# Loading order at the start of a layer-norm, attention and LoRA kernel: token halves, weight slots, small constants

### What does this kernel compute?

```python
xn = layernorm(x)                                 # mean and variance over the 4096 features
q = einsum('bse,edh->bsdh', xn, Wq) + bq          # Wq (4096, 128, 32)
k = einsum('bse,edh->bsdh', xn, Wk) + bk          # Wk (4096, 128, 8)
v = einsum('bse,edh->bsdh', xn, Wv) + bv
k, v = repeat(k, 4, -1), repeat(v, 4, -1)
scores = einsum('bsdh,bseh->bsde', q, k) / sqrt(128)
attn = einsum('bsde,bseh->bsdh', softmax(scores), v)
y = einsum('bsd,od->bso', xn, weight) + bias      # weight (4096, 4096)
lora = einsum('bsr,bor->bso', einsum('bsd,brd->bsr', xn, A), Bw)   # rank 16, adapter by batch
x = x + attn.reshape(x.shape) + y + where(use_lora, lora, 0)
```

### What was edited?

Each token tile is loaded in two halves, the left one by SyncE's queue and the right one by ScalarE's, with a semaphore for each half and buffer; ScalarE requests the next right half itself. The queue of weight slots issues slot 1 when tile 0 has landed, slots 2 and 3 when the slot before has landed, slot 4 behind tile 5, slot 5 behind tile 7, and LoRA's weights after slots 6 and 7. VectorE's work on the small constants moves from behind tile 0 to behind tile 4, and ScalarE's store of the summed Q bias from behind tile 1 to behind tile 5.

```diff
         @block.sync
-            sy.dma_start(out=xt[0][:, 0:2048], in_=x_in[0:P, 0:2048]).then_inc(s_x[0], 16)
-            for tt in range(1, NT):
+            for tt in range(NT):
                 if tt >= 3:
                     sy.wait_ge(s_nD, tt - 2)
-                    sy.wait_ge(s_nA, tt - 2)
-                sy.dma_start(out=xt[tt % 3][:], in_=x_in[tt * P:(tt + 1) * P, :]).then_inc(s_x[tt % 3], 16)
+                sy.dma_start(out=xt[tt % 3][:, 0:2048],
+                             in_=x_in[tt * P:(tt + 1) * P, 0:2048]).then_inc(s_xl[tt % 3], 16)
...
         @block.gpsimd
             for s in range(4):
+                if s == 1:
+                    g.wait_ge(s_xl[0], 16)
+                    g.wait_ge(s_xr[0], 16)
+                elif s >= 2:
+                    g.wait_ge(s_w[s - 1], 16)
                 g.dma_start(out=ring[s][:], in_=wall[s]).then_inc(s_w[s], 16)
+            g.wait_ge(s_xl[2], 32)
+            g.wait_ge(s_xr[2], 32)
+            g.dma_start(out=ring[4][:], in_=wall[4]).then_inc(s_w[4], 16)
+            g.wait_ge(s_xl[1], 48)
+            g.wait_ge(s_xr[1], 48)
+            g.dma_start(out=ring[5][:], in_=wall[5]).then_inc(s_w[5], 16)
+            for s in range(2, 4):
+                g.wait_ge(s_tr, 32)
+                g.dma_start(out=ring[4 + s][:], in_=wall[4 + s]).then_inc(s_w[4 + s], 16)
             g.dma_start(out=aall[:], in_=ah_d).then_inc(s_ab, 16)
             g.dma_start(out=brow[0:64, :], in_=bh_d).then_inc(s_ab, 16)
             g.dma_start(out=brow[64:128, :], in_=bh_d).then_inc(s_ab, 16)
-            for s in range(4):
-                if s == 2:
-                    g.wait_ge(s_tr, 32)
-                g.dma_start(out=ring[4 + s][:], in_=wall[4 + s]).then_inc(s_w[4 + s], 16)
...
         @block.scalar
-            a.dma_start(out=xt[0][:, 2048:4096], in_=x_in[0:P, 2048:4096]).then_inc(s_x0b, 16)
+            for tt in range(3):
+                a.dma_start(out=xt[tt][:, 2048:4096],
+                            in_=x_in[tt * P:(tt + 1) * P, 2048:4096]).then_inc(s_xr[tt], 16)
...
             for tt in range(NT):
...
+                a.wait_ge(s_xr[tt % 3], 16 * (tt // 3 + 1))
                 a.wait_ge(s_nmr, tt + 1)
...
                              bias=rst[tt % 2][:, 1:2], scale=rst[tt % 2][:, 0:1]).then_inc(s_nA, 1)
+                if tt + 3 < NT:
+                    a.wait_ge(s_nA, tt + 1)
+                    a.dma_start(out=xt[tt % 3][:, 2048:4096],
+                                in_=x_in[(tt + 3) * P:(tt + 4) * P, 2048:4096]).then_inc(s_xr[tt % 3], 16)
...
-                if tt == 1:
+                if tt == 5:
                     a.wait_ge(s_bqs, 1)
                     a.dma_start(out=scr_b.rearrange("j d -> d j"), in_=bqs[:],
                                 allow_slow_non_contiguous=True).then_inc(s_bqst, 16)
...
         @block.vector
             for tt in range(NT):
-                v.wait_ge(s_x[tt % 3], 16 * (tt // 3 + 1))
+                v.wait_ge(s_xl[tt % 3], 16 * (tt // 3 + 1))
                 for c in range(8):
-                    if tt == 0 and c == 4:
-                        v.wait_ge(s_x0b, 16)
+                    if c == 4:
+                        v.wait_ge(s_xr[tt % 3], 16 * (tt // 3 + 1))
...
-                if tt == 0:
+                if tt == 4:
 
                     v.wait_ge(s_small, 96)
                     v.reduce_sum(bqs[:], bq[:].rearrange("p (j r) -> p j r", r=4), axis=AX).then_inc(s_bqs, 1)
```

More of the change, by code:

```diff
@@ L167, in bank @@
             return sc[:, 512 * i:512 * (i + 1)] if i < 4 else hi[i - 4][:]
-        s_x = [sem(f"x{i}") for i in range(3)]
-        s_x0b = sem("x0b")
+        s_xl = [sem(f"xl{i}") for i in range(3)]
+        s_xr = [sem(f"xr{i}") for i in range(3)]
         s_w = [sem(f"wl{i}") for i in range(8)]
@@ L550, in _ @@
             for tt in range(NT):
-                a.wait_ge(s_x[tt % 3], 16 * (tt // 3 + 1))
-                if tt == 0:
-                    a.wait_ge(s_x0b, 16)
                 if tt == 0:
```

### What does the profiler show before the change?

How to read it: one execution, slowest core, us unless ns; L and a number is a source line. 1 busy time by engine, 2 the same in 40 slices (tenths; PEclk the granted TensorE clock), 3 DMA queues, 4 the chain that set the end, 5 groups by cost and what they waited for, 6 DMA issues and landing times.

```text
span 1109.2 us, 15074 instructions; the slowest of 8 cores (1098.6 to 1109.2 us)
## 1 busy us (share of the span) xinstructions
PE 941.8 (85%) x5768; PEld 416.6 (38%) x5768; DVE 534.0 (48%) x731; ACT 213.0 (19%) x137; POOL 27.8 (3%) x56
## 2 busy tenths in 40 slices
PE   1317989799996993899999999999998889997586
PEld 1104544344442441344444444444433334443232
DVE  2036542353355433502567767676776686322233
ACT  2015630013100330000002232232222223230000
POOL 2000010000000000000000000000000000000000
PEclk9658999999998997899999999999999999999889
DMA  9989679979999799802566465464777684647766
GB/s 244 223 142 129 200 203 205 266 248 258 269 317 336 220 262 302 287 26 67 122 154 147 121 127 145 104 154 110 158 203 187 160 209 111 143 99 197 206 201 208
DMA packets 89638, 207.13 MB, mean 187 GB/s; under 512 B 41824, under 2 KB 45920, under 8 KB 73952
## 3 DMA queue, kind: packets, MB, share of 16 engines
q1 hardware_dynamic: 74688, 146.82, 41.7%
q0 software_dynamic: 7360, 51.94, 27.4%
q10 hardware_dynamic: 7520, 7.41, 3.0%
HBM read 225.57 MB, written 32.51 MB: 233 GB/s over the span
## 4 chain that ended last, share of the span: by engine, by line
PE 44%; DMA 30%; DVE 12%; issue 8%; another core or an unknown queue 5%; ACT 1%; SPq 1%; DVEq 0%; ACTq 0%
PE pb L428 26%; DMA stage<-wq 18%; DMA jb<-xr 5%; DMA jb<-scr_y 4%; PE pb L371 3%; PE sc L371 3%; PE pb L362 3%; PE pb L525 2%; DVE bst L643 2%; DVE mbuf L796 2%; PE sc L510 2%; DVE jb L714 2%; PE sc L488 2%; DVE w L692 1%
## 5 line engine op out<-in xcount | busy, mean ns | idle before, releaser
L428 PE MATMUL pb<-xnT,w 128*128 128x512 bf16 x2048 | 482.1, 386 | 47.6 <-DVE jb L714 47.6
L428 PEld LDWEIGHTS pb<-xnT,w 128*128 128x128 bf16 x2048 | 192.1, 99 | 284.1 <-issue 80.9
L610 ACT ACTIVATE ex<-sc 128x2048 bf16<-128x2048 f32 x64 | 120.1, 1877 | 461.8 <-PE sc L514 457.6
L796 DVE TENSOR_REDUCE mbuf<-sc 128x16 bf16<-128x2048 f32 x64 | 146.3, 2286 | 88.0 <-PE sc L488 88.0
L678 DVE TENSOR_TENSOR stage<-stage 128x1024 f32<-128x1024 f32 x64 | 78.0, 1223 | 149.1 <-DMA stage<-wq 149.1
L371 PE MATMUL sc<-w,xnT 128*128 128x512 bf16 x384 | 85.8, 379 | 1.7 <-DVE w L692 1.7
L371 PE MATMUL pb<-w,xnT 128*128 128x512 bf16 x384 | 85.5, 379 | 0.0
L362 PE MATMUL pb<-w,xnT 128*128 128x512 bf16 x256 | 64.8, 415 | 22.2 <-DMA w<-wall 22.2
L714 DVE SCALAR_TENSOR_TENSOR jb<-pb,fb_sb,jb 128x512 f32<-128x512 f32 x64 | 47.8, 747 | 51.3 <-DMA jb<-xr 31.0
L352 PE MATMUL sc<-ident_sb,xn 128*128 128x128 bf16 x256 | 21.5, 260 | 52.3 <-ACT xn L565 47.1
L411 PE MATMUL sc<-xnT,w 128*128 128x512 bf16 x256 | 57.4, 386 | 8.9 <-DVE qkev L636 8.9
(11 more groups left out here) (56 smaller groups left out, 475.4 us busy)
## 6 DMA issues: line engine op xcount, KB each, us to landing
stage<-wq SPq DMA_DIRECT2D x64, 1024.0 KB, 9.8
w<-wall POOLq DMA_DIRECT2D x48, 1024.0 KB, 9.8
out<-jb SPq DMA_DIRECT2D x64, 256.0 KB, 2.6
jb<-xr SPq DMA_DIRECT2D x60, 256.0 KB, 4.5
xt<-x_in SPq DMA_DIRECT2D x7, 2048.0 KB, 25.6
scr_y<-jb SPq DMA_DIRECT2D x44, 256.0 KB, 5.8
jb<-scr_y SPq DMA_DIRECT2D x44, 256.0 KB, 4.0
scr_k<-qkev ACTq DMA_DIRECT2D x16, 128.0 KB, 9.8
```

Of the source, the lines that this page charges most:

```text
L428: t.matmul(bank(6 + half), ring[h % 3][:, i * P:(i + 1) * P], xnT[:, i * TPC + half * 512:i * TPC + (half + 1) * 512], start=(i == 0), sto ...
L610: a.activation(ex[b % 2][:], sc[:], AF.Exp, scale=QSCALE).then_inc(s_exp, 1)
L796: v.reduce_max(mbuf[tile % 2][:].rearrange("p (g i u) -> p i g u", g=4, i=8)[:, n % 8], sc[:].rearrange("p (g u e) -> p g u e", g=4, u=4), ...
```

### How fast was the old version?

| | |
|---|---|
| median of 3 runs | 1117.34 us (1115.4, 1117.34, 1189.76) |
| the profiled execution's own time | 1110.74 us |
| its span (slowest core) | 1109.2 us |
| spans of the 8 cores | 1098.6 to 1109.2 us |
| TensorE busy | 941.8 us (85%) |
| VectorE busy | 534.0 us (48%) |
| ScalarE busy | 213.0 us (19%) |
| moved by DMA | 207.13 MB, mean 187 GB/s |

### Faster or slower?

Run time went up by 0.59%.

Over 20 runs the changed kernel took 1117.83 us (median), the kernel before 1111.93 us, also over 20 runs: a ratio of 1.0059, 95% interval 1.0038 to 1.0080. The start became shorter as foreseen in kind, and none of it reached the end.

A forecast was written before the change was run, and what follows sets the result against it. Until about 445 us the Q weights, and behind them the DMA engines, were taken to set the time. About 25 us of idling won less 9 us anew gave 16 us, from 1117 to 1101 us, range 1082 to 1114.

The forecast's parts named there:

- the DMA engines, and behind them the Q loads, set the time up to about 445 us: Up to the second Q projection: the last Q load closes at 444.5 us, with engines full from 250 to 330 us.
- VectorE's stand of 50 us for the small constants: At the front, VectorE stands 50.38 us until 71.69 us for the last small constant; the change takes constants off that path.
- the fourth weight slot lands near 46 us: First K projection of token tile 0: the slot, at 58.50 us before, lands near 46 us; the projection ends near 50.
- the first half of K ended at 140 us and not at 124: Token phase: after seven more tiles of 3.3 plus 6.91 us, the last projection ends near 124 us instead of 159.56.
- most of the 36 us is given back: After the token phase, some 36 us earlier: slots 6 and 7, LoRA's weights and most Q weights still must be moved.
- what can be won is idle time of the DMA engines: DMA idle shares of 0.34 of 28, 0.11 of 55 and 0.16 of 56 us, about 25 us together, can be won.
- Some 9 us of idling should come up anew: DMA engines: about 9 us of new idle time, while weights wait for tokens, is set against the gain.
- 25 - 9 = 16 us: Net gain for the kernel: about 25 us of DMA idle time won, less some 9 us of new idling.
- The base of the forecast, 1117 us: Whole kernel before the change: the median of 1117 us from which the gain of 16 us was taken.
- The strongest other side: Behind the tokens: transfers once done in the shadow of the 50 us pile up, idling grows, nothing won, 1120 us.
- the cost of the store in 4-byte pieces moves and stays: Store of the summed Q bias: it now meets the first Q loads instead of token loads, its cost unchanged; no size given.

### Why was the prediction wrong?

The main cause of the outcome (1117.83 against 1111.93 us, ratio 1.0059): the token phase ends 18 us earlier (140.1 against 157.8 us, mean of the cores), but by 222 us the DMA engines have moved no more than before (204.1 against 206.1 GB/s), because the weights of slots 4 and 5 and LoRA's are released only behind token tiles 5 and 7 and the last transposes. While they are held back the engines idle from 56 to 83 us (share 0.38 as the mean of the cores, 0.84 before), and what they did not do there stands in the way of the Q weights later. Two pairs of kernels that differ by this release alone show it. Released right behind slot 3, with all else as in the change, the kernel took 0.9914 of the time before, not 1.0059. And with the constants' work and the bias store moved as in the change, and nothing else, it took 0.9914; with the late release added to that, 1.0046.

Point by point:

- That the DMA engines, and behind them the Q loads, set the time up to about 445 us was right in the main. After the change the engines are full from 139 to 194 us (1.01) and from 250 to 330 us (1.01), and with half of the first ten Q loads left out the kernel took 0.9931 of the time before.
- That VectorE's stand of 50 us for the small constants goes away was right. It is worth 0.9%: with that work and the bias store moved and the rest as before, the kernel took 0.9914.
- The estimate that the fourth weight slot lands near 46 us, for which the prediction gives no working, was wrong: the slot let TensorE go on at 66.97 us. Slots 1, 2 and 3 took 27.97, 15.84 and 9.89 us from request to landing. Behind the first figure are two slots, since slot 0 landed only near 28 us, and the token tiles of two other queues; the last slot had the engines almost to itself. The Trainium skill, in "DMA: Bandwidth & Descriptors", section "Queues, rings and completion order", says that each DMA engine serves the queues that have work in turn, a packet at a time; the trace agrees: in those 27.97 us the three queues moved 332, 368 and 367 packets, and the one with the weights got 2.10 of some 7.1 MB. From the late slot came the next miss: the first half of K ended at 140 us and not at 124 (the prediction's own terms, 50 us and seven times 3.3 + 6.91 us, give 121.5).
- The forecast that most of the 36 us is given back, and that what can be won is idle time of the DMA engines, named the right mechanism. The idle time before (one less the DMA share, times the length of a stretch) was read rightly: 25 us from 111 to 250 us on one core, 22.9 us as the mean of the eight, which the next figures are too. But not all of it could be won: the 7.6 us of it from 194 to 250 us stayed at 7.6 us. From 111 to 194 us 15.4 us fell to 4.1, so 11.3 us were won.
- The step that failed is the term that sets this off, "Some 9 us of idling should come up anew". From 56 to 83 us alone the idle time rose from 4.4 to 16.7 us, 12.3 us anew, which is more than the 11.3 us won, so that 25 - 9 = 16 us became about nothing: the first 222 us hold 25.3 us of idling before and 25.3 us after. The prediction saw that weights would wait for tokens, and did not ask what else the engines could do while slots 4 and 5 and LoRA's weights are held back. They had next to nothing: no further token tile had a free buffer until slot 3 let TensorE, and behind it VectorE, go on (VectorE waits 37.95 us, until 70.65 us).
- The base of the forecast, 1117 us, was the median of three runs; over 20 runs it is 1111.93 us. This put the forecast of 1101 us some 5 us too high, so it hides a part of the miss and causes none of it.
- The strongest other side that it named, that the transfers pile up after the tokens and nothing is won, at 1120 us, is what happened.
- That the cost of the store in 4-byte pieces moves and stays fits what the traces show. Before, the engines moved 132 GB/s from 83 to 111 us, where the store is, and 220 GB/s from 111 to 139 us; after, with the store requested at 110.6 us, it is 238 and 97 GB/s (means of the cores). No run leaves the store out, so its price is not measured.

The halves of the token tiles are a second cost, which the change as it stands does not show. With the weight slots put back as before but the halves kept, the kernel took 1.0011, against 0.9914 with whole tiles. The right halves stand in ScalarE's queue behind the small constants, the longest 65.0 us from request to landing, and VectorE waited 11.43 us for one. The Trainium skill, on the same page under "Issuing engines are not separate DMA queues", says that transfers from several issuing engines run on the same DMA engines and that only issue time is saved; in this pair of runs the second queue won nothing and lost about 1%.

What stays open: the bytes by 222 us explain that nothing was won, and of the loss of 5.9 us only a part (204.1 against 206.1 GB/s over 222 us are 0.44 MB, or 1.6 us at the 280 GB/s of the stretch from 250 us on). At the end of the second half of Q the kernel is 3.2 us behind (518.1 against 514.9 us). The constants with the late release alone show a loss of the same size (1.0046), so neither the halves nor the slots released one behind the other are needed for it; no run shows where the rest arises. It is also untested whether slots 4 and 5 or LoRA's weights matter more, and whether VectorE could take out the second half of K before the first ten Q loads, behind which its program puts it.

### What carries over to other kernels?

Where transfers bound a stretch, an earlier phase is worth only the bytes that it lets the DMA engines move earlier: add them up to the end of that stretch, not the waits of the engines. The idle shares say where to look, but not how much it is worth: with the constants moved and the weights released late the engines idled 4.5 us less in the first 222 us than before, moved less (203.1 against 206.1 GB/s), and the kernel took 1.0046. A rule that holds transfers back, so that urgent ones go first, has to say what the queues do once the urgent ones are stuck behind full buffers; here slots 4 and 5 and LoRA's weights, issued early, turned 1.0059 into 0.9914. And before a tile that something waits for goes into a queue with many tiny transfers, look at their landing times there.

### What did the runs show of the hardware that was not expected?

A constant of 0.5 KB, the last of six small ones behind one of 512 KB in a queue that also carried token halves, landed 76.7 us after its request with all weight slots issued at once; with the slots held back it was 43.6 us. The store of 1024 pieces of 4 bytes (4 KB in all) took 22.7 us to land before and 19.2 us after. With slots 4 and 5 and LoRA's weights released right behind slot 3, the 14 us from the store's request on (111 to 125 us) show the engines 0.91 busy at 11 GB/s: a busy share alone does not say that bytes move. And three queues at work together moved nearly the same number of packets, 332, 368 and 367, while the weights' packets, cast on the way, took 45.4% of the engines' time and the others 32.5% and 22.7%.
